# Second FFNs of the first two blocks: one joint stage in two halves of the channels

### What is the reference?

```python
def _L0_attn_ref(x, ...):
    ...                               # layer norm, token shift, k, v, r, recurrent scan, x + (r * wkv) @ Wo
    kk = jnp.square(jax.nn.relu((0.5 * yn + 0.5 * yp) @ Wfk))      # 1024 -> 4096
    rr = jax.nn.sigmoid(yn @ Wfr)
    return x + rr * (kk @ Wfv)                                     # 4096 -> 1024
def _L0_ffn_ref(x, ...):
    h = (x - mu) * jax.lax.rsqrt(var + EPS) * ln_gamma + ln_beta
    y = jax.nn.silu(h @ _dequant(fc1_q, fc1_scales, G) + fc1_bias) # 1024 -> 4096
    z = y @ _dequant(fc2_q, fc2_scales, G) + fc2_bias              # 4096 -> 1024
    return x + 0.5 * z
# _dequant: (q - 128) * scales, one scale for 128 rows of a column; q holds int32 from 0 to 255
x = _layernorm(x + _L0_attn_ref(x, ...))
x = _layernorm(x + _L0_ffn_ref(x, ...))
```

### What does the change do?

Stages (0,1) and (1,1) become two halves of one joint stage. The first half does 2048 of the 4096 channels for both blocks, the second half the rest: 8 up tiles and 8 down tiles per half, each tile cast and rescaled once, stored, and used for block 0 and block 1. Down runs in four groups per half (output half, block), each of 4 tiles; partial sums of the first half go to `rr` (block 0) and `acc[1]` (block 1), to which the second half adds. In the first half the first four tiles serve block 0 and then block 1. Block 0's result is normalised and stored from `rr`, so that block 2's gate matmuls (`fr`) move into stage (2,0); tables of blocks 2 and 3 are moved along.

```diff
-FALL = FPRE + 32 * 2 * NB
+FALL = FPRE + 32 * (2 * NB - 1)
-ROWS = {0: [(1, 0)], 1: [(1, 64), (2, 0)], 2: [(2, 64)], 3: [(2, 128)]}
+ROWS = {0: [(1, 0)], 1: [(1, 64), (2, 0)], 2: [(2, 64)], 3: [(2, 128)], 4: [(2, 192), (3, 0)]}
...
+                 fr=[197 + i for i in range(8)],
...
+    if b == 3:
+        ku = [34, 35, 37, 38, 40, 41, 43, 47]
+        p.update(za=[14, 14, 15, 15], tr=18, mix=[18 + 2 * n // 3 for n in range(24)], k=ku,
+                 v=[u + 1 for u in ku])
...
+JOINT_UP = [[(t, blk, mm) for t0, t1, nb in ((0, 4, 0), (0, 4, 1)) for t in range(t0, t1)
+             for blk in (nb,) for mm in range(2)]
+            + [(t, blk, mm) for t in range(4, 8) for blk in range(2) for mm in range(2)],
+            [(t, blk, mm) for t in range(8) for blk in range(2) for mm in range(2)]]
...
+            def joint_up(pos, o):
+                h = pos - 2
+                t, blk, mm = JOINT_UP[h][o]
+                tile = weights(pos, t)
+                if o >= 4:
+                    pe.wait_ge(a_up, 32 * pos + o - 3)
...
+                if t == 0 and mm == 0:
+                    pe.wait_ge(a_evC, 2 * blk + 2)
+                    pe.wait_ge(v_evC, 6 * blk + 6)
...
+            def joint_down(pos, g, q, j):
+                h, hf, blk = pos - 2, g // 2, g % 2
+                tile = weights(pos, 8 + 4 * hf + q)
+                pe.wait_ge(a_up, 32 * pos + 32)
+                if q == 0 and g:
+                    before = 16 * h + 4 * (g - 1) + j + 1
+                    pe.wait_ge(v_acD if h else v_jz, before - 16 * h)
+                for u in range(4):
+                    m = 16 * blk + 4 * q + u
+                    ins = pe.matmul(ps[j][:], hid[:, 512 * m + 128 * j:512 * m + 128 * (j + 1)],
+                                    tile[:, 512 * u:512 * (u + 1)],
+                                    start=(q == 0 and u == 0), stop=(q == 3 and u == 3))
...
+            def joint_stage(pos):
+                steps = JOINT_STEPS[pos - 2]
+                for unit in range(32):
+                    joint_up(pos, unit)
+                    for s, u in steps[unit]:
+                        scale(s, u)
+                    rows.to(pos, unit)
+                for unit in range(32, 48):
+                    g, q = divmod(unit - 32, 4)
+                    n = len(steps[unit])
+                    for j in range(TT):
+                        joint_down(pos, g, q, j)
+                        for s, u in steps[unit][n * j // 4:n * (j + 1) // 4]:
+                            scale(s, u)
+                    rows.to(pos, unit)
...
+                    if b == 2:
+                        act.wait_ge(out_d[0][j], 16)
                     act.activation(out=half(rr[j], hf), in_=ps[banks[b, 40 + i][0]][:],
                                    func=AF.Tanh).then_inc(a_fr, 1)
...
+            def joint_evict(h, g, j):
+                hf, blk = g // 2, g % 2
+                a = joint_acc(blk, j, hf)
+                ve.wait_ge(p_jd, 16 * h + 4 * g + j + 1)
+                if h == 0:
+                    ve.wait_ge(g_b2, 4 * blk + j + 1)
+                    ve.scalar_tensor_tensor(out=a, in0=half(acc[blk][j], hf), scalar=2.0,
+                                            in1=ps[j][:], op0=OP.mult,
+                                            op1=OP.add).then_inc(v_jz, 1)
+                else:
+                    ve.wait_ge(v_jz, 4 * g + j + 1)
+                    ve.tensor_tensor(out=a, in0=a, in1=ps[j][:], op=OP.add).then_inc(v_acD, 1)
```

More of the change, by code:

```diff
@@ L99, with joint, fplace @@
 PLAN = [plan_of(b) for b in range(NB)]
+def joint(pos):
+    return pos in (2, 3)
 def fseq(pos, t):
-    return FPRE + 32 * pos + t
+    if pos < 3:
+        return FPRE + 32 * pos + t
+    return FPRE + (80 if pos == 3 else 32 * (pos - 1)) + t
+def fplace(n):
+    k = n - FPRE
+    if k < 64:
+        return divmod(k, 32)
+    if k < 96:
+        return 2 + (k - 64) // 16, k % 16
+    return k // 32 + 1, k % 32
+JOINT_UP = [[(t, blk, mm) for t0, t1, nb in ((0, 4, 0), (0, 4, 1)) for t in range(t0, t1)
+             for blk in (nb,) for mm in range(2)]
+            + [(t, blk, mm) for t in range(4, 8) for blk in range(2) for mm in range(2)],
+            [(t, blk, mm) for t in range(8) for blk in range(2) for mm in range(2)]]
@@ new lines, with joint_tile, joint_steps @@
+JOINT_LAST = [[max(o for o in range(32) if JOINT_UP[h][o][0] == t) for t in range(8)]
+              for h in range(2)]
+def joint_tile(s):
+    h, i = divmod(s, 16)
+    return 8 * h + i if i < 8 else 16 + 8 * ((i - 8) // 4) + 4 * h + i % 4
+JOINT_SEQ = {joint_tile(s): s for s in range(32)}
+def joint_steps(h):
+    at = [[] for _ in range(48)]
+    first = {2: 0, 3: 2, 4: 6, 5: 10, 6: 16, 7: 20} if h == 0 else {2: 2, 3: 6, 4: 10, 5: 14,
+                                                                    6: 18, 7: 22}
+    for i in range(2, 18):
+        s = 16 * h + i
+        if s >= 32:
+            continue
+        for u in range(4):
+            if i < 8:
+                pair = (h == 0 and i < 4) or (h == 1 and i == 7)
+                unit = first[i] + (u // 2 if pair else u)
+            elif i < 12:
+                unit = 24 + 2 * (i - 8) + u // 2
+            else:
+                unit = (33, 36, 40, 41, 43, 45)[i - 12] + (u // 2)
+            at[unit].append((s, u))
+    return at
@@ new lines, with stored_at, freed_at, cast_here @@
+JOINT_STEPS = [joint_steps(h) for h in range(2)]
+def stored_at(h, unit):
+    done = [s for s, u in JOINT_STEPS[h][unit] if u == 3]
+    return ([0, 1] if h == 0 and unit == 0 else []) + done
+def freed_at(h, unit):
+    if unit < 32:
+        return [t for t in range(8) if JOINT_LAST[h][t] == unit]
+    g, q = divmod(unit - 32, 4)
+    return [8 + 4 * (g // 2) + q] if g % 2 else []
+def cast_here(n):
+    pos, t = fplace(n)
+    return n < FPRE or pos in (0, 2, 3) or (pos == 1 and t >= 16)
+def stored_here(n):
+    pos, t = fplace(n)
+    return n < FPRE or (pos == 0 and t < 16) or (pos == 1 and t >= 16) or joint(pos)
@@ L106, in aseq, with stage_count @@
 def aseq(b, i):
     return APRE + 20 * (b - 1) + i
[L110 to L117, removed]
+def stage_count(pos):
+    return pos if pos < 2 else pos - 2
 def mix_count(b, s, c):
@@ L209, in build_program @@
         a_lnD, a_rsD = sem("a_lnD"), sem("a_rsD")
+        p_jq, p_jd, v_jz = sem("p_jq"), sem("p_jd"), sem("v_jz")
         a_lnC, a_rsC, a_evC = sem("a_lnC"), sem("a_rsC"), sem("a_evC")
@@ L286, in freed_f @@
                 return p_fr, 4 if n == 6 else 8
-            pos, t = divmod(n - FPRE, 32)
+            pos, t = fplace(n)
+            if joint(pos):
+                if t < 8:
+                    return p_up, 32 * pos + JOINT_LAST[pos - 2][t] + 1
+                hf, q = divmod(t - 8, 4)
+                h = pos - 2
+                return (p_jd, 16 * h + 8 * hf + 8) if q == 3 else (p_jq, 6 * h + 3 * hf + q + 1)
             if t < 16:
@@ L290, in freed_f @@
             hf, q = divmod(t - 16, 8)
-            return (p_dn, 8 * pos + 4 * hf + 4) if q == 7 else (p_q, 14 * pos + 7 * hf + q + 1)
+            i = stage_count(pos)
+            return (p_dn, 8 * i + 4 * hf + 4) if q == 7 else (p_q, 14 * i + 7 * hf + q + 1)
         def freed_a(n):
@@ L329, in build_program @@
             for i in order:
-                k = 4 + (i % 2 if b == 2 and 20 <= i < 28 else i % 4)
+                k = 4 + (i % 2 if b == 2 and 20 <= i < 36 else i % 4)
                 if b == 0 and (20 <= i < 24 or 28 <= i < 32):
@@ L357, in turned_part, with joint_acc, result, norm_d @@
             return (d_trL if part else d_trC), (32 if part else 64 * b + 32), 256 * part, 256
+        def joint_acc(blk, j, hf):
+            return half(acc[1][j] if blk else rr[j], hf)
+        def result(b, j):
+            return acc[b % 2][j] if b else rr[j]
+        def norm_d(b):
+            return "C" if b == 1 else "D"
         def up_bank(pos, m):
@@ L476, in weights @@
                 tile, ld, n = ring_f(fseq(pos, t))
-                if pos == POS[0, 1]:
-                    pe.wait_ge(v_dq, 4 * t + 4)
+                if joint(pos):
+                    pe.wait_ge(v_dq, 4 * (16 * (pos - 2) + t) + 4)
                 else:
@@ L500, in up @@
                         pe.wait_ge(v_TB, 8 * b + 8)
[L501 to L504, removed]
+                    if m == 0 and w == 1:
                         if k in TURN_ACT:
@@ L557, in down @@
                     ins.then_inc(p_q, 1)
-            def scale(t, u):
-                n = 4 * t + u
+            def joint_up(pos, o):
+                h = pos - 2
+                t, blk, mm = JOINT_UP[h][o]
+                tile = weights(pos, t)
+                if o >= 4:
+                    pe.wait_ge(a_up, 32 * pos + o - 3)
+                elif h == 0:
+                    pe.wait_ge(v_d, 12 + o + 1)
+                else:
+                    pe.wait_ge(v_jz, 12 + o + 1)
+                if t == 0 and mm == 0:
+                    pe.wait_ge(a_evC, 2 * blk + 2)
```

(168 more changed lines are left out.)

### Where does the old version spend its time?

The page is one execution under the profiler, slowest core; times in us unless marked ns, Lnnn a source line. Parts: engine busy times, 40 slices in busy tenths (PEclk is TensorE's granted clock), DMA queues, the critical chain, the costliest instruction groups (busy, mean ns, idle before and its releaser), DMA issues.

```text
span 2493.3 us, 36991 instructions; the slowest of 8 cores (2472.5 to 2493.3 us)
## 1 busy us (share of the span) xinstructions
PE 2390.5 (96%) x11072; PEld 1081.8 (43%) x11072; DVE 1227.1 (49%) x2195; ACT 822.9 (33%) x1334; POOL 205.5 (8%) x168
## 2 busy tenths in 40 slices
PE   5789999789999999999999999999999999999998
PEld 2334434334444444444444444444444444444454
DVE  6867665566433664346633655326543466333212
ACT  5354153141221614234241523216142252413041
POOL 1210210121010001100011001100011000110010
PEclk9999999899999999999999999999999999999999
DMA  9999678999755645565546645556455655455453
GB/s 181 255 223 226 160 186 194 190 221 224 233 171 193 191 137 183 177 205 173 170 139 205 210 148 173 170 188 197 143 169 167 204 194 163 151 161 178 136 177 127
DMA packets 203720, 454.72 MB, mean 182 GB/s; under 512 B 98128, under 2 KB 98128, under 8 KB 203536
## 3 DMA queue, kind: packets, MB, share of 16 engines
q1 hardware_dynamic: 189136, 399.93, 50.8%
q0 software_dynamic: 14400, 52.44, 13.4%
HBM read 422.94 MB, written 60.82 MB: 194 GB/s over the span
## 4 chain that ended last, share of the span: by engine, by line
PE 78%; DMA 9%; DVE 5%; SPq 3%; issue 2%; ACT 2%; POOL 0%; DVEq 0%; ACTq 0%; POOLq 0%
PE ps L551 33%; PE ps L510 26%; PE ps L453 4%; PE ps L435 4%; PE ps L428 4%; PE ps L470 4%; PE ps L391 3%; SPq L1365 2%; DMA wF<-wo 1%; DMA s_fr<-wF 1%; DMA wF<-wfk 1%; PE ps L569 1%; DVE bsA L831 1%; DMA TC<-z 1%; DMA TA<-z 1%
## 5 line engine op out<-in xcount | busy, mean ns | idle before, releaser
L551 PE MATMUL ps<-wF,hid 128*128 128x512 bf16 x4096 | 919.7, 380 | 11.9 <-DMA wF<-wfv 10.3
L551 PEld LDWEIGHTS ps<-wF,hid 128*128 128x128 bf16 x4096 | 400.8, 98 | 499.0 <-issue 19.0
L510 PE MATMUL ps<-TB,wF 128*128 128x512 bf16 x2048 | 457.4, 382 | 17.3 <-DMA wF<-wfk 8.9
L510 PE MATMUL ps<-TC,wF 128*128 128x512 bf16 x1984 | 446.2, 381 | 4.3 <-ACT hid L798 3.7
L510 PEld LDWEIGHTS ps<-TB,wF 128*128 128x128 bf16 x2048 | 200.8, 98 | 264.5 <-issue 28.0
L510 PEld LDWEIGHTS ps<-TC,wF 128*128 128x128 bf16 x1984 | 194.6, 98 | 241.5 <-issue 11.7
L800 ACT ACTIVATE hid<-ps,vec 128x512 bf16<-128x512 f32 x256 | 175.4, 690 | 340.6 <-PE ps L510 340.4
L1112 DVE SCALAR_TENSOR_TENSOR acc<-acc,ps 128x512 f32<-128x512 f32 x64 | 43.7, 687 | 358.1 <-PE ps L551 358.1
L798 ACT ACTIVATE hid<-ps 128x512 bf16<-128x512 f32 x256 | 151.8, 594 | 190.1 <-PE ps L510 188.9
L1269 POOL TENSOR_TENSOR acc<-acc,b2q 128x1024 f32<-128x1024 f32 x32 | 75.5, 2358 | 1377.3 <-ACT acc L769 1377.3
L1165 DVE TENSOR_TENSOR hid<-hid 128x512 bf16<-128x512 bf16 x256 | 108.2, 428 | 110.9 <-ACT hid L798 110.8
(11 more groups left out here) (120 smaller groups left out, 1856.8 us busy)
## 6 DMA issues: line engine op xcount, KB each, us to landing
wF<-s_w SPq DMA_DIRECT2D x224, 512.0 KB, 3.9
wF<-s_fk SPq DMA_DIRECT2D x112, 512.0 KB, 5.0
wF<-s_fv SPq DMA_DIRECT2D x96, 512.0 KB, 3.5
wA<-s_kv SPq DMA_DIRECT2D x56, 512.0 KB, 4.5
x<-xcore SPq DMA_DIRECT2D x32, 512.0 KB, 7.4
wF<-wfv POOLq DMA_DIRECT2D x32, 512.0 KB, 9.1
wF<-q POOLq DMA_DIRECT2D x32, 512.0 KB, 10.8
s_w<-wF SPq DMA_DIRECT2D x32, 512.0 KB, 8.8
```

Of the source, the lines that this page charges most:

```text
L510: ins = pe.matmul(up_bank(pos, m)[:], tile[:, o:o + 128], src[:, 512 * k:512 * (k + 1)], start=(i == 0), stop=(i == KT - 1))
L551: ins = pe.matmul(ps[j][:], hid[:, 512 * m + 128 * j:512 * m + 128 * (j + 1)], tile[:, 512 * u:512 * (u + 1)], start=(m == 0), stop=(m == 31))
```

### How fast was the old version?

| | before |
|---|---|
| time, median of 3 runs | 2495.38 us (2494.91 to 2571.08) |
| the profiled execution's own time | 2494.88 us |
| its span on the slowest core | 2493.3 us (cores: 2472.5 to 2493.3) |
| TensorE matmul busy | 2390.5 us, 96% of the span |
| VectorE, ScalarE, GpSimd busy | 1227.1, 822.9, 205.5 us |
| moved by DMA | 454.72 MB |
| HBM read, written | 422.94 MB, 60.82 MB |

### What was predicted before the run?

It took TensorE to bound the kernel where the change acts. About 14 us gained, less 2 us for bank hand-overs and 1 us for later inputs, made net 11 us: 2484 us, range 2469 to 2497.

### Faster or slower?

New time over old: 1.0032, so close to no change.

| | before | changed |
|---|---|---|
| time, median of 9 runs each | 2496.85 us | 2505.55 us |
| ratio to before | | 1.0032, 95% interval 1.0022 to 1.0042 |
| span of the profiled execution, slowest core | 2493.3 us | 2505.8 us |
| moved by DMA | 454.72 MB | 437.94 MB |
| TensorE matmul busy | 2390.5 us | 2398.2 us |

The kernel became a third of a per cent slower, about 8 us, although the 16.8 MB of block 1's reloads are gone. The page's slices hardly tell: the same lines of the changed kernel's page.

The account below looks back on a forecast made before the run.

Parts of the forecast that it names:

- 14 us gained: Block 0's second FFN: of 16.5 us of waits and slow clock, some 2 us stay and about 14 us can go.
- 2 us lost to hand-overs of the banks: Joint stage: more frequent bank hand-overs, each at most 1.5 us and mostly hidden by three other banks, cost 2 us.
- 1 us to later inputs: Block 1's turned input wanted after eight channel units, and block 2's gate waiting until block 0's result left rr: 1 us.
- the 12.0 us that TensorE's scale matmuls waited: Block 0's second FFN: scale matmuls waited 12.0 us in all for VectorE's rescale, which waited for cast tiles.
- 2 us of the first tiles: First tiles' rescales, still at the end of block 1's first FFN: some 2 us of waiting stays.
- the 1.5 us booked for it: Block 0's second FFN: TensorE waited 1.5 us for a bank at the half-way hand-over.
- the 3 us of clock: Block 0's second FFN: twice a wait was followed by eight matmuls of about 3.4 us, usually 1.89: about 3 us.
- The way to end slower that was named: Block 1's turned input, queued among casts, and the gate's store come late, stopping TensorE some 25 us: about 2507 us.

### Why was the prediction wrong?

The forecast was 2484 us, 11 us faster: 14 us gained, 2 us lost to hand-overs of the banks and 1 us to later inputs. The kernel became 8 us slower.

**The main cause.** The joint stage was made slower by what stands ahead of the rescales and evictions in VectorE's order. VectorE is only half busy (49% of the span), but it takes its instructions in order, and block 2's attention work had kept its old places in the units while rescales and bank hand-overs moved in beside it. Three stops of TensorE came of it: 4.6 us behind block 2's layer norm, 2.3 us behind the sums that prepare its FFN input, 2.4 us behind a gate product of its attention that itself waited for ScalarE. Behind each stop eight matmuls ran at half pace, which cost some 1.6 us more. Moving just this VectorE work to later units, with the joint stage otherwise as it was, brought the kernel from 1.0032 to 0.9984 of before (intervals 1.0022 to 1.0042 and 0.9973 to 0.9996), and the joint stage from 298.4 to 287.4 us; moving the norm and sums alone gave 1.0006, the gate products alone 1.0017. The Trainium skill, "TensorE: Matmul & The Clock Gate", under "Architectural detail", calls VectorE's queue strict first in, first out; the trace agrees, with a rescale that started at 720.64 us, behind 6.6 us of layer norm.

**The forecast gain, some 14 us: too large.** It put the 12.0 us that TensorE's scale matmuls waited in the old stage (0,1) down to late cast tiles, but for 2 us of the first tiles. The old trace's pieces say otherwise. 4.2 us belonged to the first three tiles (0.72, 0.22, 0.99, 0.22, 1.82 and 0.22 us; the longest stood behind block 1's normalisation on VectorE), and these stayed. 4.6 us were a late tile; VectorE idled for 4.45 us until it landed (lines of the kernel before):

```profile
520.80 1.29 DVE L1148 SCALAR_TENSOR_TENSOR wF<-wF,ps 128x512 bf16<-128x512 bf16 x2 [4.45 <-DMA wF<-q]
521.63 0.38 PE L569 MATMUL ps<-srt,selsb 96*128 96x512 bf16 x1 [4.40 <-DVE wF L1148]
```

1.7 us stood behind a mix operation waiting for ScalarE, and 1.6 us behind the half-way hand-over, so that this one hand-over cost 3.1 us and not the 1.5 us booked for it. Of the 3 us of clock, half stood behind the first tiles. The part that halving the tiles' pace can take away was thus 4.6 us and 1.5 us of slow matmuls behind it, some 6 of the 14 us. That part was right: no wait for a cast tile is left in the joint stage, and the DMA share of the stretch from 500 us fell from 1.04 to 0.70.

**The forecast cost of hand-overs, 2 us: the step that failed.** TensorE may fill one of the four banks again only when VectorE has evicted it. The forecast took the one old wait of 1.5 us as the most that such a hand-over costs, and counted on the three other banks to hide it. It did not ask what VectorE has to do before the evictions. On the slowest core three hand-overs of the joint stage stopped TensorE, for 2.36, 1.54 and 2.27 us, and two of them were followed by slow matmuls worth 3.1 us: 9.3 us in place of 2. With the rescales and 0.5 us for ScalarE, the joint stage's waits behind the first three tiles sum to 13.38 us (0.50 + 2.36 + 1.05 + 1.54 + 4.61 + 2.27 + 1.05). With the three long stops removed, 7.3 us of stops remain there; the joint stage and (2,0) then sum to 451.6 us against 452.7 before. So even then only 1.1 us of the forecast net gain of 11 us shows in these stages; whether those smaller stops are all that stands between was not tried.

**The wait at the layer norm was not in the forecast at all.** The rescales used to be finished within (0,1); spread over both halves, they meet block 2's layer norm in the second one, at units 28 to 31. It cost 4.6 us and the 1.7 us of slow matmuls behind it, where the forecast had no term.

**The way to end slower that was named** (block 1's turned input late, the gate held by the store of block 0's result, 2507 us) came near the measured 2505.55 us by luck: the mechanism was another, and its own terms, 2484 + 25, give 2509. The turned input was no wait at the unit where it is now wanted. In (2,0) a wait of 0.9 to 3.7 us, put down to the gate's weights, appeared; with the gate's matmuls given room the wait went and nothing was gained (1.0036 of before). Without the gate's own 13.8 us (2,0) grew by 1.5 us, close to the 1 us booked for later inputs.

### What carries over to other kernels?

When work that TensorE waits for is moved or stretched over another stage, write down what else stands in the waiting-for engine's program in those units, and above all what there waits in turn for TensorE or a third engine: an engine that is half idle can still be late. An idle total by releaser is not one cause; take it apart by the moment and by what the releaser itself was waiting for before booking it as removable. Give the off-path work a later place in the same step that brings the on-path work in, and look where it lands: moved behind one hand-over, block 2's norm and sums stood ahead of the next two and cost 0.87 and 1.23 us there.

### What did the runs show of the hardware?

Here the clock made short stops dear. Granted TensorE clock right behind two of the stops, and in the stretch after the second, on the changed kernel's slowest core (stretch, length, busy time of TensorE, its weight loads, VectorE, ScalarE and GpSimd with their counts, granted clock, DMA share, GB/s):

```profile
721.50:724.80 3.30, 3.29 (x8) 1.13 (x9) 1.71 (x3) 0.00 (x0) 0.00 (x0) 0.50 0.59 183
744.80:748.00 3.20, 3.20 (x9) 1.07 (x8) 3.20 (x7) 0.00 (x0) 0.00 (x0) 0.50 0.00 0
748.00:752.00 4.00, 4.00 (x20) 1.84 (x19) 1.66 (x3) 0.00 (x0) 1.50 (x2) 1.00 0.00 0
```

A stop of 2.3 us was followed by 3.2 us at 0.50, that is 1.2 GHz, and then 1.00 again. The Trainium skill, "TensorE: Matmul & The Clock Gate", Part 1, names these two rates, a clock at half when the engine has been idle and a full one after sustained work; the trace agrees here, 0.50 and 1.00. How long a stop must be is not fixed by these traces: a stop of 1.82 us at the first tiles' scales lowered the clock in the kernel before (eight matmuls in 3.41 us), while in the changed kernel the slowest core took 1.89 us for eight behind the same stop, and another core of the same execution 3.42 us.
